# Counts as the stationary operand in the second layer's sums, with a shared end

## What was changed

In the sums the two operands change places: the counts of one slot (120 columns) are stationary and the features (96 columns) stream. The result comes out turned already, 120 x 96, so that the transpose and one of the two copies are left out. So that the 120 counts of a slot lie at one stride (99 elements), the key becomes offset x 99 + slot, where it was slot x 12 + offset. The gathered products, and the window product behind them, stand behind the last step but two of a pass (the fourth of six) instead of the third. At the end, for six of the seven chunks, VectorE sums two banks of three; the third is copied to SBUF by ScalarE and added in three steps by GpSimd.

```diff
+SHARED = SLOTS // OUT_CHUNK
-WINDOWS_AT = ONLINE // 2 - 1
-ADD_AT = WINDOWS_AT + 2
-TURN_AT = WINDOWS_AT - 1
+def windows_at(i):
+    return len(online_tiles(i)) - 3
...
-                  .rearrange("p (t s n) -> p t s n", t=CTILES, n=SPAN)
+                  .rearrange("p (t c) -> p t c", c=COUNTED)
...
+        parts_sb = [oh[:, :, :].rearrange("p t n -> p (t n)")[:, 512:512 + BANK_SLOTS * SPLIT]
+                    .rearrange("p (s r d) -> p s r d", r=PARTS, d=D) for oh in onehot]
...
-        counted_ps = last_bank[0:SPLIT, 0:SPREAD]
-        turned_ps = win_bank[0:SPREAD, 2 * WIN:2 * WIN + SPLIT]
+        counted_ps = last_bank[0:SPREAD, 0:SPLIT]
...
                 sp.wait_ge(s_nm_add[1], c + 1)
+                if c < SHARED:
+                    sp.wait_ge(s_parts_add, PARTS * (c + 1))
                 sp.dma_start(out[:, a:b, :], x_nm[:, a:b, :]).then_inc(s_out, 16)
...
+            for c in range(SHARED):
+                a = c * OUT_CHUNK + 2 * BANK_SLOTS
+                nodes = x_nm[:, a:a + BANK_SLOTS, :]
+                pool.wait_ge(s_parts, c + 1)
+                for n in range(PARTS):
+                    if n:
+                        pool.wait_ge(s_parts_add, PARTS * c + n)
+                    pool.tensor_tensor(nodes, nodes, parts_sb[c % 2][:, :, n, :], ALU.add)\
+                        .then_inc(s_parts_add, 1)
...
-            def counted_out(i):
+            def counted_out(i, u):
                 act.wait_ge(s_counted, i - 1)
-                if not isinstance(i, int) or i >= 3:
-                    act.wait_ge(s_turned, i - 2)
-                act.activation(counted_t[:, :], counted_ps, ACT.Copy).then_inc(s_counted_t, 1)
-
-            def turned_out(i, u):
-
-                act.wait_ge(s_turned, i - 1)
                 if not isinstance(i, int) or i >= 4:
                     act.wait_ge(s_counted_win, i - 3)
-                act.activation(counted_sb[u][:, :], turned_ps, ACT.Copy).then_inc(s_counted_sb, 1)
+                act.activation(counted_sb[u][:, :], counted_ps, ACT.Copy).then_inc(s_counted_sb, 1)
...
+            for c in range(SHARED):
+                act.wait_ge(s_nm[1], c + 1)
+                if c >= 2:
+                    act.wait_ge(s_parts_add, PARTS * (c - 1))
+                act.activation(parts_sb[c % 2].rearrange("p s r d -> p (s r d)"),
+                               counts_ps[c % 2][:, 2, 0:BANK_SLOTS * SPLIT], ACT.Copy).then_inc(s_parts, 1)
...
+            by_slot = [c.rearrange("p t (n s) -> p (t n) s", n=SPAN) for c in counts]
...
-                        pe.wait_ge(s_counted_t, i - 1)
+                        pe.wait_ge(s_counted_sb, i - 1)
                 for s in piece(i, k):
-                    mm = pe.matmul(counted_ps.rearrange("d (t n) -> d t n", n=SPAN), h_split[:, s, :],
-                                   counts[1 - u][:, :, s, :],
+                    mm = pe.matmul(counted_ps, by_slot[1 - u][:, :, s], h_split[:, s, :],
                                    start=(s == 0), stop=(s == SLOTS - 1))
...
-                pe.transpose(turned_ps, counted_t[:, :], identity[0:SPLIT, 0:SPLIT]).then_inc(s_turned, 1)
...
-                    if k == TURN_AT and (not isinstance(i, int) or i >= 2):
-                        turned(i)
-                    if k == WINDOWS_AT:
+                    if k == windows_at(i):
...
-                    dve.scalar_tensor_tensor(out=keys, in0=keys, scalar=float(SPAN), in1=offset,
+                    dve.scalar_tensor_tensor(out=keys, in0=offset, scalar=float(COUNTED // SPAN), in1=keys,
                                              op0=ALU.mult, op1=ALU.add).then_inc(s_keys, 1)
...
-                    a, b = c * OUT_CHUNK, min((c + 1) * OUT_CHUNK, SLOTS)
+                    a, b = c * OUT_CHUNK, min(c * OUT_CHUNK + 2 * BANK_SLOTS, SLOTS)
...
-                    if t == ADD_AT:
+                    if t == windows_at(i) + 2:
```

More of the change, by code:

```diff
@@ L202, in in_keys @@
             return space_keys[:, a:a + n].rearrange(f"p ({dims}) -> p {dims}", **sizes)
-        counted_t = sb("counted_t", [SPLIT, SPREAD])
         counted_sb = [sb(f"counted_sb{u}", [SPREAD, SPLIT]) for u in range(2)]
@@ L304, in build @@
         s_total = sem("s_total")
+        s_parts = sem("s_parts")
+        s_parts_add = sem("s_parts_add")
         s_out = sem("s_out")
@@ L355, in build @@
         s_counted = sem("s_counted")
-        s_counted_t = sem("s_counted_t")
-        s_turned = sem("s_turned")
         s_counted_sb = sem("s_counted_sb")
@@ L449, in pre_in @@
                 sp.wait_ge(s_counted, i - 1)
-                sp.dma_start(counts[u][:, 0:PRE, :, :].rearrange("p t s n -> p (t s n)"),
+                sp.dma_start(counts[u][:, 0:PRE, :].rearrange("p t c -> p (t c)"),
                              pre_table[i, :, :]).then_inc(s_pre_in[u], 16)
@@ L732, in counts_out @@
                 if old:
-                    counted_out(i)
+                    counted_out(i, u)
                 for k, t in enumerate(online_tiles(i)):
-                    if k == TURN_AT + 1 and old:
-                        turned_out(i, u)
                     act.wait_ge(s_counts_mm, online_before(i) + k + 1)
                     act.activation(
-                        counts[u][:, t, :, :].rearrange("p (b s) n -> p b (s n)", b=3),
+                        counts[u][:, t, :].rearrange("p (b c) -> p b c", b=3),
                         counts_ps[(online_before(i if isinstance(i, int) else FIRST_PRE + u) + k) % 2][:, :, 0:BANK_KEYS],
@@ L753, in _ @@
             for u in range(2):
-                counted_out(PAIRS + u)
-                turned_out(PAIRS + u, u)
+                counted_out(PAIRS + u, u)
+            for c in range(SHARED):
[4 more added lines that the diff above has]
+                               counts_ps[c % 2][:, 2, 0:BANK_SLOTS * SPLIT], ACT.Copy).then_inc(s_parts, 1)
         @block.tensor
@@ L807, in parts_to_node_major @@
                         pe.wait_ge(s_nm_add[1], c - 1)
+                        pe.wait_ge(s_parts, c - 1)
                     for s in range(c * OUT_CHUNK, min((c + 1) * OUT_CHUNK, SLOTS)):
@@ L1006, in _ @@
                 counted_sums(PAIRS, 0, k)
-            turned(PAIRS)
+            pe.wait_ge(s_acc[1], PAIRS)
             pe.wait_ge(s_counted_acc, PAIRS - 2)
@@ L1010, in _ @@
             pe.wait_ge(s_counted_acc, PAIRS - 1)
-            pe.wait_ge(s_counted_t, PAIRS)
-            pe.transpose(turned_ps, counted_t[:, :], identity[0:SPLIT, 0:SPLIT]).then_inc(s_turned, 1)
             counted_window(PAIRS + 1, 1)
@@ L1325, in key_steps @@
                     dve.wait_ge(s_keys, 5)
-                    dve.tensor_scalar(keys, keys, -1.0, None, ALU.add).then_inc(s_keys, 1)
+                    dve.tensor_scalar(keys, keys, -float(COUNTED // SPAN), None, ALU.add).then_inc(s_keys, 1)
             dve.wait_ge(s_source, 1)
@@ L1378, in add_parts @@
                             AX.X, ALU.add).then_inc(s_total, 1)
-                    dve.wait_ge(s_total, 3 * c + len(pieces))
+                    dve.wait_ge(s_total, 2 * (c + 1))
                     dve.tensor_tensor(x_nm[:, a:b, :], x_nm[:, a:b, :], total[:, 0:b - a, :], ALU.add)\
@@ L1514, in second_layer @@
                         place_counted(i, u)
-                    if t == WINDOWS_AT + 1:
+                    if t == windows_at(i) + 1:
                         with dve.If(flag):
@@ L1534, in second_layer @@
                         flag = dve.value_load(table[0:1, i, ANY_COL:ANY_COL + 1], min_val=0, max_val=1)
-                    if t == ADD_AT - 2:
+                    if t == windows_at(i):
                         gathered_base = base_of(i, 0)
-                    if t == ADD_AT - 1 and old:
+                    if t == windows_at(i) + 1 and old:
                         counted_base = base_of(i - 2, BASE_COL)
```

## The computation

```python
def _L1_gnn_ref(feat, eps, edge_src, edge_dst):
    neigh = jax.ops.segment_sum(feat[edge_src], edge_dst, num_segments=feat.shape[0])
    return (1.0 + eps) * feat + neigh
...
h = jnp.maximum(_layernorm(x, axis=-1), 0.0)
x = x + _L1_gnn_ref(h, L1_gnn_eps, src, dst)
return x
```

## Baseline

| | us |
|---|---|
| median of 3 runs | 3054.37 (3053.5 to 3057.95) |
| profiled execution, its own time | 3057.07 |
| span of its trace | 3055.3 |
| TensorE busy, matmul / weight load | 2512.1 / 1907.1 |
| VectorE, ScalarE, GpSimd busy | 2621.1, 2465.5, 2162.6 |

### One profiled run, no edit

One profiled execution on the slowest core, in us unless ns is written; L12 is line 12 of the kernel. 1 busy time (PEld: TensorE's weight loads), 2 busy tenths in 40 slices (PEclk: granted clock), 3 DMA queues, 4 the chain that ended last, 5 costly groups with the idle time before them and its releaser, 6 DMA issues.

```text
span 3055.3 us, 82088 instructions
## 1 busy us (share of the span) xinstructions
PE 2512.1 (82%) x21529; PEld 1907.1 (62%) x21530; DVE 2621.1 (86%) x5050; ACT 2465.5 (81%) x5717; POOL 2162.6 (71%) x2188
## 2 busy tenths in 40 slices
PE   5777777777777777877777777775999999999999
PEld 3555555555555555555555555553888888888887
DVE  7999999999999999999999999997666666666665
ACT  4688888888888888888888888884877777777774
POOL 7677777777777777777777777774666666666663
PEclk8899999999999999999999999996999999999998
DMA  3223222322332333233233323222444444444443
GB/s 105 57 75 92 90 83 84 91 89 78 92 91 78 89 91 91 76 91 92 74 93 90 88 78 91 81 86 75 145 144 146 158 144 146 158 144 148 156 144 109
DMA packets 199337, 315.47 MB, mean 103 GB/s; under 512 B 112351, under 2 KB 172960, under 8 KB 174368
## 3 DMA queue, kind: packets, MB, share of 16 engines
q1 hardware_dynamic: 130434, 274.78, 25.7%
q0 software_dynamic: 68864, 40.21, 8.1%
HBM read 192.39 MB, written 122.41 MB: 103 GB/s over the span
## 4 chain that ended last, share of the span: by engine, by line
PE 39%; POOL 21%; issue 17%; DVE 9%; ACT 6%; DMA 6%; DVEq 1%; SPq 0%; ACTq 0%; POOLq 0%
POOL z_split L508 21%; PE last_bank L940 15%; PE banks L973 10%; PE banks L880 8%; DMA z_split<-table,idx 4%; ACT space_keys L628 3%; DVE space_edges L1246 3%; ACT space_nodes L738 2%; PE banks L852 2%; DVE space_edges L1239 2%; DMA idx<-in_src 1%; PE win_bank L789 1%; PE banks L864 1%; PE win_bank L958 1%; DVE h_split L1343 1%
## 5 line engine op out<-in xcount | busy, mean ns | idle before, releaser
L508 POOL DMA_INDIRECT z_split<-table,idx x1564 | 1518.1, 971 | 515.1 <-issue 477.0
L880 PE MATMUL banks<-w_sb,space_edges 128*128 128x256 f32 x3136 | 788.0, 396 | 303.7 <-DVE space_edges L1246 299.1
L880 PEld LDWEIGHTS banks<-w_sb,space_edges 128*128 128x128 f32 x3136 | 597.0, 197 | 461.8 <-ACT space_edges L604 185.6
L558 POOL DMA_INDIRECT z_split<-table,idx x588 | 601.1, 1022 | 298.2 <-DMA idx<-in_src_gathered 143.5
L789 PE MATMUL win_bank<-onehot,space_keys 128*32 128x128 f32 x3128 | 378.7, 274 | 153.2 <-DVE space_keys L1278 153.0
L613 ACT ACTIVATE space_edges<-neg_iota,neg_loc 128x128 f32<-128x128 f32 x1564 | 476.5, 394 | 0.7 <-DVE fallback_rows L1137 0.7
L789 PEld LDWEIGHTS win_bank<-onehot,space_keys 128*32 128x32 f32 x3128 | 326.2, 110 | 230.4 <-DVE acc_sb L1196 223.7
L1257 DVE TENSOR_REDUCE space_keys<-space_edges 128x256 f32<-128x2048 f32 x196 | 444.7, 2269 | 0.0
L640 ACT ACTIVATE space_nodes<-banks 128x396 bf16<-128x396 f32 x576 | 284.7, 494 | 197.7 <-PE banks L864 193.1
L738 ACT ACTIVATE space_edges<-banks 128x1188 bf16<-128x1188 f32 x298 | 341.2, 1163 | 118.5 <-PE banks L973 118.5
L973 PE MATMUL banks<-space_keys,is_part 128*128 128x396 bf16 x1788 | 387.6, 334 | 33.7 <-DVE space_keys L1478 17.9
(11 more groups left out here) (140 smaller groups left out, 3185.8 us busy)
## 6 DMA issues: line engine op xcount, KB each, us to landing
pre_table<-space_nodes SPq DMA_DIRECT2D x96, 1188.0 KB
space_edges<-pre_table SPq DMA_DIRECT2D x48, 1188.0 KB
space_nodes<-pre_table SPq DMA_DIRECT2D x48, 1188.0 KB
z_split<-table,idx POOLq DMA_INDIRECT x2152
space_keys<-in_edge_t SPq DMA_DIRECT2D x196, 128.0 KB
idx<-in_src SPq DMA_DIRECT2D x196, 4.0 KB
sh<-in_sh SPq DMA_DIRECT2D x196, 16.0 KB
table<-h_split SPq DMA_DIRECT2D x5, 384.0 KB, 2.3
```

The source lines that it names most:

```text
L508: pool.indirect_dma_start(out=z[j][:, t, :], out_offset=None, in_=table_dram, in_offset=bass.IndirectOffsetOnAxis(ap=idx[j][:, t:t + 1], a ...
L558: pool.indirect_dma_start(out=z_split[u][:, t, :], out_offset=None, in_=table_2, in_offset=bass.IndirectOffsetOnAxis(ap=idx[u][:, t:t + 1] ...
L880: mm = pe.matmul(w_ps[q][:, t, :], hid[q][:, t * P:(t + 1) * P], w2_sb[:, :], start=True, stop=True)
```

## Forecast, written ahead of the run

The prediction took TensorE's chain in the second layer, mainly the sums, as the bound. At an unchanged 53 ns, 3054 - 9 - 4 gave about 3042 us, range 2950 to 3085; with the stream as limit, about 2955 us.

## Timing with the edit

Run time went up by 55.0%.

The changed kernel took 4735.34 us (median of 4 runs, 4730.53 to 4737.16); the kernel before, beside it, 3053.93 us. The ratio is 1.5502, 95% interval 1.5482 to 1.5523: 1681 us slower, far outside the range. The span of its trace is 4732.6 us.

The account below looks back on a forecast made before the run.

Parts of the forecast that it names:

- What bounds the stage: Second layer: TensorE alone fills the chain of waits, the sums holding 51.6% of it and the count products 33.8%.
- Whether the stream or the load sets 53 ns: Sums, second layer: if the 96 streamed columns set the pace, 42.5 ns; if the stationary load paces too, nothing won.
- "unchanged" as likeliest: Sums keep their pace of 53 ns, so only the small gains count: about 3042 us.
- The cap that GpSimd's gathers would have put on a faster pass: GpSimd's six gathers, 1.02 us and about 0.3 us issue each, some 8 us a pass, cap the gain near 95 us.
- The price of the strided load, 56 ns: Stationary block of the sums: small transposes at 120 ns, half clock, 128 columns, taken as some 56 ns for 120 columns.
- strongest way to a slower kernel: Strided load of 120 columns paces the sums at 56 ns: 29 us more, less 13, about 3070 us; slower 0.40.
- The small gains, 9 us from the turn and up to 4 at the end: Turn leaves the chain, 0.09 us in some 96 passes; six of VectorE's 20 end reductions move to ScalarE and GpSimd.
- the gathered products one step later cost nothing: Second layer: later gathered products only move work within TensorE's queue, costing nothing while the gathers have slack.

## Looking back

### Why the prediction was wrong

**Main cause: the counts of one slot now lie 198 bytes apart, and a matmul operand with one 2-byte element in each 16 bytes or more cost 1.6 to 1.8 ns for every column it reads.** Here 120 such columns are 200 ns, where a sum took 53 ns. Read contiguously, with all else of the change in place, a sum took 54 ns and the kernel 3048.3 us; with the operands swapped back and the counts streamed at the same stride, 219 ns and 4952.66 us; with 96 feature columns strided in the kernel before, 159 ns and 4067.84 us. The loss comes with the stride, in either role and on either tile, and goes with it. Before, the 120 counts were read as 10 runs of 12 neighbours.

**What bounds the stage: right.** It was TensorE's queue, paced by the sums, before; it still is, busy for 2199.57 of 2200 us.

**Whether the stream or the load sets 53 ns, with "unchanged" as likeliest: right for contiguous counts.** The pace was 54 ns with a block of 120 neighbouring columns and 96 streamed ones, not the 43 ns that the stream alone would allow. Had there been no stride, 3048 us would have stood against the 3042 us forecast. Which operand holds the pace stays open: in both orders one of the two had 120 columns and the other 96, and no run narrowed both. The cap that GpSimd's gathers would have put on a faster pass was added up too low: six gathers of 1.02 us with 0.3 us of issue each are 7.9 us of a pass of 9.15, so some 120 us over 96 passes and not 95; no run came near it.

**The price of the strided load, 56 ns: the step that failed.** The prediction carried 120 ns, the pace of transposes with a strided load of 128 float32 columns at half clock, over to full clock by halving it, and to the 2-byte counts by the number of columns. A sum took 200 ns. Neither move holds.
- The halving. With the counts read contiguously, the transposes at the end, again with a strided load of 128 float32 columns but with 96 columns streamed instead of 32, ran at full clock. This is one group of them in the windows and in the timeline (start us, us, what) of that run:

```profile
3028.00:3031.60 3.60, 3.60 (x30) 3.58 (x30) 1.56 (x3) 0.57 (x1) 0.86 (x2) 1.00 0.00 0
```

```profile
3027.95 3.63 PEld L821 LDWEIGHTS banks<-identity,acc_sb 96*128 96x128 f32 x30 [0.81 <-DVE acc_sb L1498]
```

  30 in 3.63 us are 121 ns each, what those with 32 streamed columns took at half clock. At half clock, in the changed kernel, these wider transposes came every 161 ns (90 in 14.46 us), so something in them follows the clock, but at full clock they stopped at 121 ns, not at the 60 ns of a halved load or the 80 of a halved pace. The sums show the same more directly: at the stride of 198 bytes 20 of them took 3.99 us at half clock and 3.95 us in a stretch that was three quarters at full clock. Neighbouring columns do halve: 120 of them in a block took 99 ns a sum at half clock and 54 ns at full.
- The transfer between types. 120 ns for 128 float32 columns are 0.94 ns a column; the 2-byte columns cost 1.67 ns. Without the halving the estimate would have been 112 ns a sum, 59 ns more than before, and 59 ns x 98 x 97 = 561 us: slower beyond doubt, and still a third of the loss. Why a strided 4-byte column was cheaper was not tried.

So the forecast's strongest way to a slower kernel named the right place, the strided load, and sized it at 3 ns a sum, 29 us in all, where it was 147 ns a sum.

**The clock: not foreseen.** In the second layer the granted clock was 1.00 before and 0.55 after, though TensorE stood idle for only 0.43 of 2200 us. It was 0.55 with a sum every 200 ns, 0.56 with a sum every 219 ns (the counts streamed at the stride) and 0.98 with a sum every 159 ns (the strided features); what brought it down no run separates. What it costs is read from the other products, since the strided sums are the same at either level: three count products take 0.99 us at half clock and 0.50 us at full. By the chain of waits the 18 of a pass grew from 34.5% of 9.15 us to 21.7% of 26.4 us, 2.6 us more, and the gathered and window products from 0.6 to 1.1 us. So of the 17.2 us that a pass lost, about 14.4 are the stride (98 x 147 ns) and about 3 the clock that followed; the 0.6 us of a pass in which the chain ran through ScalarE before (6.4% of 9.15) are hidden now.

**The small gains, 9 us from the turn and up to 4 at the end: 5 us at most, and the end's part came with a faster clock.** With contiguous counts the kernel was 5 us faster than before (3048.3 us against 3053.68). The turn's 0.09 us a pass left the chain, but 1.4 ns more for each of 98 sums is 0.13 us, and the pass was 9.16 us against 9.15. At the end, six of VectorE's 20 reductions moved to ScalarE and GpSimd. From the start of the 98 transposes there to the end of the span took 3055.3 - 3034.17 = 21.1 us before and 4732.6 - 4711.35 = 21.2 us in the changed kernel: at about the same clock nothing was won, as the transposes, 161 ns each, kept TensorE busy without a gap for 90 of the 98. With contiguous counts it took 3047.0 - 3027.95 = 19.1 us, but there the clock was 1.00, against 0.50 to 0.66 before, and no run shows what the moved reductions gave without that. So a saving at the end within the 4 us forecast is luck as much as foresight. That the gathered products one step later cost nothing fits the unchanged pass with contiguous counts; no run moved them alone.

On strides, the Trainium skill ("SBUF — State Buffer", section "Door 1: The DMA port swizzle") says that SBUF is read in lines of 16 bytes, 8 bf16 values, and that each access that moves to a new line pays a penalty. The run that gave each step of a pass another stride agrees on the size: the pace is about flat from 8 elements on (214, 219, then 196 to 199 ns). The allowance of the Trainium skill there, that a stride is free up to 8 bf16 values and two hits to a line absorb the latency, is not what was measured: two columns in each 16 bytes (stride 4) took 108 ns, four (stride 2) 58 ns.

On the load, the Trainium skill ("TensorE: Matmul & The Clock Gate", section "LDWEIGHTS (loading the stationary operand)") prices it at the number of columns over 1.2, in ns: 100 ns for 120 columns. Read as a pace, that fits the 99 ns of a sum with 120 neighbouring columns at half clock; at full clock such sums came every 54 ns, and there the measurement decides against the figure.

### What to carry to other kernels

Before an operand changes place or layout, count how many separate 16-byte stretches each column list touches, not only how many columns it has. For a stationary block of 120 columns of 2 bytes at full clock, 30 stretches cost 58 ns a sum, little more than the 54 ns of neighbouring columns, 60 cost 108 and 120 cost 214; 120 as a stream cost 219. The float32 loads here were cheaper by the column, so that price should not be carried over to other types. A transpose that is saved by storing its input at a stride may move the cost into every read: here 0.09 us of turn a pass was exchanged for 14.4 us of sums. And a time read at half clock may only be halved for full clock if a row shows that this kind of instruction, with this layout of its operands, follows the clock: here neighbouring columns did and strided ones did not.

### What the runs showed of the hardware

- A strided read of 2-byte elements as a matmul operand cost 1.66 to 1.67 ns a column at 194 and 198 bytes as a stationary block (159 ns / 96, 200 ns / 120) and 1.83 ns as a stream (219 ns / 120).
- As a stationary block it cost the same at half and at full clock: 20 sums took 3.99 us at clock 0.50 and 3.95 us mostly at 1.00 (198 bytes); 3.96 us at 1.00 (64 bytes). A block of 120 neighbouring columns took 99 ns a sum at half clock and 54 ns at full.
- The cost grew with the stride up to 16 bytes and was about flat above (58, 108, 214 ns at 4, 8, 16 bytes; 196 to 219 ns from there to 198), odd or even.
- Transposes with a strided load of 128 float32 columns came every 120 ns at half clock with 32 streamed columns, every 161 ns at half clock with 96, and every 121 ns at full clock with 96.
- The granted clock was about half for 2200 us (0.55) while TensorE was busy in all but 0.43 us of them.
